# Where the residual is added: transfer transposes after each half, or TensorE transposes at the end

## The edit

The residual block after the shared expert goes, and so do its buffers. After both halves, a new loop adds the residual for all 16 tiles: GpSimd's queue loads `xf` into three buffers on a semaphore of its own (the first three loads wait only for the loads of the projection back), TensorE transposes `acc` in f32 into PSUM, VectorE adds from PSUM, and SyncE stores. The sum is no longer rounded to bf16 on the way.

```diff
@@ emit_ffn_phase
-    accb = [ab.take(1024), ab.take(1024)]
-    tb = [ab.take(1024), ab.take(1024)]
-    xb2 = [af.take(1024), af.take(1024)]
-    ob = [af.take(1024), af.take(1024)]
...
-            if shared and RESID:
-                for j in range(m * 8, m * 8 + 8):
-                    x_tok = sch.emit("sync", ... xb2[sl] <- xf tile j)
-                    cast_tok = sch.emit("vector", ... accb[sl] <- acc tile j)
-                    dt_tok = sch.emit("sync", do_dt, ...)      # 8 x dma_start(transpose=True)
-                    add_tok = sch.emit("vector", ... ob[sl] <- tb[sl] + xb2[sl])
-                    st_tok = sch.emit("sync", ... out tile j <- ob[sl])
@@ build_nc
+        s_xl = en(nc.semaphore("s_xl"))
@@ after emit_ffn_phase(...)
+            fence_f = sch.fence()
+            af.reset_to(2048)
+            xb2 = [af.take(1024) for _ in range(3)]
+            ob = [af.take(1024), af.take(1024)]
+            xb2_free = [[uv_tok], [uv_tok], [uv_tok]]
+            ob_free = [list(fence_f), list(fence_f)]
+            rtr_free = [list(fence_f), list(fence_f)]
+            for j in (range(OWN_T) if RESID else ()):
+                sl = j % 2
+                xsl = j % 3
+                x_tok = sch.emit("gpsimd", lambda e, j=j, xsl=xsl: e.dma_start(
+                    out=xb2[xsl], in_=xf[j * 128:(j + 1) * 128, :]),
+                    waits=xb2_free[xsl], inc=s_xl, inc_k=16)
+                def do_trr(e, j=j, sl=sl):
+                    r = None
+                    for dc in range(8):
+                        r = e.transpose(ps[:, sl * 1024 + dc * 128: sl * 1024 + (dc + 1) * 128],
+                                        acc[:, dc * OWN + j * 128: dc * OWN + (j + 1) * 128],
+                                        idf_sb)
+                    return r
+                tr_tok = sch.emit("tensor", do_trr, waits=fence_f + rtr_free[sl], inc=s_t)
+                o_tok = sch.emit("vector", lambda e, sl=sl, xsl=xsl: e.tensor_add(
+                    ob[sl], ps[:, sl * 1024:(sl + 1) * 1024], xb2[xsl]),
+                    waits=[tr_tok, x_tok] + ob_free[sl], inc=s_v)
+                rtr_free[sl] = [o_tok]
+                xb2_free[xsl] = [o_tok]
+                st_tok = sch.emit("sync", lambda e, j=j, sl=sl: e.dma_start(
+                    out=out[j * 128:(j + 1) * 128, :], in_=ob[sl]),
+                    waits=[o_tok], inc=s_st, inc_k=16)
+                ob_free[sl] = [st_tok]
```

More of the change, by code:

```diff
@@ L157, in emit_ffn_phase @@
     t_sb = [af.take(512), af.take(512)]
-    accb = [ab.take(1024), ab.take(1024)]
-    tb = [ab.take(1024), ab.take(1024)]
-    xb2 = [af.take(1024), af.take(1024)]
-    ob = [af.take(1024), af.take(1024)]
-    env["resid_state"] = dict(accb_free=[(), ()], tb_free=[(), ()],
-                              xb2_free=[(), ()], ob_free=[(), ()])
     for dc in range(8):
@@ L292, in emit_ffn_phase @@
             expert_fence = comb_tok[7]
-            if shared and RESID:
-                rs = env["resid_state"]
-                xf = env["xf"]; out = env["out"]
-                for j in range(m * 8, m * 8 + 8):
[L297 to L324, removed]
 def build_nc(debug_stage=4):
@@ L399, in build_nc @@
         s_w = en(nc.semaphore("s_w"))
-        sch = Sched([s_t, s_v, s_s, s_ld, s_st, s_w])
+        s_xl = en(nc.semaphore("s_xl"))
+        sch = Sched([s_t, s_v, s_s, s_ld, s_st, s_w, s_xl])
         sch.own(s_t, "tensor"); sch.own(s_v, "vector"); sch.own(s_s, "scalar")
@@ L465, in build_nc @@
                      waits=fence, inc=s_st, inc_k=16)
-            sch.emit("sync", waits=[sch.tok(s_st), sch.tok(s_ld), sch.tok(s_w)])
+            sch.emit("sync", waits=[sch.tok(s_st), sch.tok(s_ld), sch.tok(s_w), sch.tok(s_xl)])
             sch.finalize()
@@ L861, in build_nc @@
                 w1b=w1b, w2b=w2b, w3b=w3b, ws1b=ws1b, ws2b=ws2b, ws3b=ws3b,
-                precast_tok=precast_tok, xf=xf, out=out))
+                precast_tok=precast_tok))
+            fence_f = sch.fence()
+            if not RESID:
+                fence_f = fence_f
+            af.reset_to(2048)
+            xb2 = [af.take(1024) for _ in range(3)]
+            ob = [af.take(1024), af.take(1024)]
+            tr_free2 = list(fence_f)
+            xb2_free = [[uv_tok], [uv_tok], [uv_tok]]
[24 more added lines that the diff above has]
+                ob_free[sl] = [st_tok]
         if debug_stage < 4:
```

## What the kernel has to compute

```python
x = L0_attn_qz                      # (2, 8192, 1024) f32
xn = _layernorm(x, axis=-1)
x = x + _L0_attn_ref(xn, ternary_factor_u, ternary_factor_v) \
      + _L0_ffn_ref(xn, Wr, rb, W1, W2, W3, Ws1, Ws2, Ws3)

def _L0_attn_ref(qz, u, v):         # 16 heads of 64
    qz_u = heads(qz @ u.T * SCALE); qz_v = heads(qz @ v.T * SCALE)
    qh = sigmoid(einsum('bcsr,bctr->bcst', qz_u, qz_v))
    qh_v1 = einsum('bcst,bctr->bcsr', qh, qz_v)
    qh_v2 = einsum('bcst,bcsr->bctr', qh, qz_u)
    return (rows(qh_v1) @ u + rows(qh_v2) @ v) * SCALE

def _L0_ffn_ref(x, ...):            # 8 experts, top 2, and a shared one
    # w_full: softmax over the two best of the 8 logits, zero elsewhere
    h = (x @ W1[e]) * silu(x @ W3[e]);  out = sum_e w_full[e] * (h @ W2[e])
    return out + ((x @ Ws1) * silu(x @ Ws3)) @ Ws2
```

## Baseline

| | before |
|---|---|
| three timed runs (us) | 11528.82, 11807.02, 11929.56 |
| median (us) | 11807.02 |
| the profiled execution's own time (us) | 11602.99 |
| its span, slowest core (us) | 11601.2 |
| spans of the eight cores (us) | 11397.2 to 11601.2 |
| granted TensorE clock of the cores | 0.822 to 0.839 |
| TensorE busy (us) | 9567.0 (82%) |
| ScalarE busy (us) | 4735.1 (41%) |
| VectorE busy (us) | 1300.0 (11%) |
| mean transfer rate (GB/s) | 55 |

### One profiled run, no edit

The page is one execution under the profiler, slowest core; times in us unless marked ns, Lnnn a source line. Parts: engine busy times, 40 slices in busy tenths (PEclk is TensorE's granted clock), DMA queues, the critical chain, the costliest instruction groups (busy, mean ns, idle before and its releaser), DMA issues.

```text
span 11601.2 us, 93231 instructions; the slowest of 8 cores (11397.2 to 11601.2 us)
## 1 busy us (share of the span) xinstructions
PE 9567.0 (82%) x35504; PEld 2978.6 (26%) x35504; DVE 1300.0 (11%) x2161; ACT 4735.1 (41%) x4795; POOL 24.5 (0%) x50
## 2 busy tenths in 40 slices
PE   2000667779999999999999999998999994999995
PEld 1000333321112222122221211223344442444442
DVE  1000333320000000000000000001122221222221
ACT  0000111126568997579996975891000100100000
POOL 0000000000000000000000000000000000000000
PEclk7555888877578998589996975898899997999997
DMA  9999222220000000000000000001233333333332
GB/s 120 111 112 110 73 69 69 73 62 9 15 10 17 17 17 17 9 17 17 17 17 9 17 17 9 17 9 50 75 97 99 87 98 89 89 95 95 91 98 87
DMA packets 747276, 639.52 MB, mean 55 GB/s; under 512 B 299736, under 2 KB 631640, under 8 KB 741216
## 3 DMA queue, kind: packets, MB, share of 16 engines
q1 hardware_dynamic: 739456, 511.90, 15.8%
q0 software_dynamic: 7392, 121.65, 9.6%
HBM read 671.24 MB, written 197.13 MB: 75 GB/s over the span
## 4 chain that ended last, share of the span: by engine, by line
PE 53%; ACT 28%; another core or an unknown queue 8%; issue 3%; DMA 3%; DVE 3%; SPq 1%; ACTq 0%; DVEq 0%
ACT arena_b L800 27%; PE ps L219 9%; PE ps L774 9%; PE ps L225 9%; PE ps L793 8%; PE ps L264 8%; PE ps L595 4%; PE ps L623 4%; DMA arena_f<-xf 2%; SPq L308 1%; DVE arena_f L282 1%; ACT arena_f L516 1%; PE ps L843 1%; PE ps L847 1%
## 5 line engine op out<-in xcount | busy, mean ns | idle before, releaser
L800 ACT ACTIVATE arena_b<-ps 128x1024 bf16<-128x1024 f32 x4096 | 4188.6, 1024 | 1157.3 <-PE ps L793 979.9
L774 PE MATMUL ps<-arena_b 128*64 128x512 bf16 x8192 | 2975.2, 451 | 8.9 <-ACT arena_b L800 6.8
L793 PE MATMUL ps<-arena_b 64*128 64x512 bf16 x8192 | 2891.7, 439 | 38.6 <-ACT arena_b L800 26.8
L234 ACT ACTIVATE arena_b<-ps 128x1024 bf16<-128x1024 f32 x288 | 295.0, 1024 | 3055.5 <-PE ps L225 3055.4
L219 PE MATMUL ps<-arena_b 128*128 128x512 bf16 x4608 | 1102.7, 395 | 190.0 <-DMA arena_b<-w3b 163.5
L569 PE MATMUL ps<-idb_sb,arena_b 128*128 128x128 bf16 x512 | 64.7, 306 | 1447.7 <-ACT arena_b L560 1182.9
L774 PEld LDWEIGHTS ps<-arena_b 128*64 128x64 bf16 x8192 | 609.8, 115 | 2155.4 <-issue 2150.2
L264 PE MATMUL ps<-arena_b 128*128 128x512 bf16 x4608 | 1030.4, 387 | 50.9 <-DVE arena_b L237 47.7
L225 PE MATMUL ps<-arena_b 128*128 128x512 bf16 x4608 | 1065.8, 385 | 0.0
L793 PEld LDWEIGHTS ps<-arena_b 64*128 64x128 bf16 x8192 | 471.2, 97 | 2124.3 <-issue 2117.9
L516 ACT ACTIVATE arena_f<-arena_f 128x1024 f32<-128x1024 f32 x64 | 67.6, 1057 | 1836.2 <-DMA arena_f<-xf 1760.7
(11 more groups left out here) (70 smaller groups left out, 1230.8 us busy)
## 6 DMA issues: line engine op xcount, KB each, us to landing
arena_b<-w2b SPq DMA_DIRECT2D x128, 1024.0 KB
arena_b<-w1b SPq DMA_DIRECT2D x128, 512.0 KB
arena_b<-w3b SPq DMA_DIRECT2D x128, 512.0 KB
arena_f<-xf SPq DMA_DIRECT2D x80, 512.0 KB
w1b<-w POOLq DMA_DIRECT2D x8, 4096.0 KB, 448.0
w2b<-w POOLq DMA_DIRECT2D x8, 4096.0 KB, 485.6
w3b<-w POOLq DMA_DIRECT2D x8, 4096.0 KB, 524.5
zu_fm<-arena_b SPq DMA_DIRECT2D x16, 1024.0 KB, 4.6
```

Source lines behind the costliest of these rows:

```text
L234: si_tok = sch.emit("scalar", lambda e, pp=pp, wsl=wsl: e.activation(sl_sb[wsl], ps3[pp], AF.Silu), waits=[mm_tok] + sl_free[wsl], inc=s_s)
L774: r = e.matmul(qh_ps[p0:p0 + 64, sgg * 512:(sgg + 1) * 512], tmbuf[sl][:, t * 64:(t + 1) * 64], A_sb2[tp2][b][:, sg * 512:(sg + 1) * 512], ...
L793: r = e.matmul(psc[b][:, sg * 512:(sg + 1) * 512], fmbuf[r0:r0 + 64, t * 128:(t + 1) * 128], ownbuf[r0:r0 + 64, sgg * 512:(sgg + 1) * 512] ...
L800: sig_tok[(t, b)] = sch.emit("scalar", lambda e, b=b, tp2=tp2: e.activation(A_sb2[tp2][b], psc[b], AF.Sigmoid), waits=[sc_tok] + list(last ...
```

## Forecast, written ahead of the run

Bound: a TensorE chain through the expert passes, standing nearly still during both residual writes. Saving 142 between the halves and 46 at the end, 188 us of 11601.2, gave about 11413; likeliest median 11450, between 11320 and 11680.

## On the chip

Change in run time: -1.7%.

| | before | after |
|---|---|---|
| median of 10 runs (us) | 11663.53 | 11428.66 |
| fastest of 10 runs (us) | 11519.02 | 11326.35 |
| span of the profiled execution, slowest core (us) | 11601.2 | 11330.3 |
| spans of its eight cores (us) | 11397.2 to 11601.2 | 11219.5 to 11330.3 |

The changed kernel is faster: 0.9833 of the time before, with a 95% interval from 0.9773 to 0.9893. The ratio leaves out executions that were disturbed, with a lower clock on one die; the medians of the table contain them.

A forecast was written before the change was run, and what follows sets the result against it.

The forecast's parts named there:

- The wait between the halves: First matmul of the second half: its 143.42 us wait, against 1.11 at an ordinary boundary, goes; about 142 us saved.
- The final residual: At the end: sixteen tiles of 5.5 us, load and store on two queues, 90 us against 136, so 46 saved.
- TensorE's transposes: In the residual at the end: eight per tile at 344 ns, 2.8 us, overlapping with the transfers.
- The lost rest: Second half without a pause: clock 0.85 instead of 0.98, about 265 us lost, span about 11680 us; slower: 0.03.
- The likeliest median: Whole kernel: 11450 us, a little above the 11413 us from the profiled run, as runs before spread to 11930 us.

## Review

### Why the prediction was right

**The main cause.** The kernel became faster by about 199 us per core, 1.7%, because sixteen tiles of residual, each 17 us of load, transfer transposes, add and issue of the store, one after the other, became sixteen tiles of 5 us. With eight of them between the halves and eight at the end, the old kernel stood 142 + 136 = 278 us; the new one stands 2 + 77 = 79 us. Of the 12 us per tile, 10.9 were the eight transfer transposes, issued 1.24 us apart. With TensorE's transposes but the loads put back on the stores' queue the final residual still took only 94 to 104 us.

**The wait between the halves.** The prediction took 142 us away there, from the first matmul's wait of 143.42 us against 1.11 at an ordinary boundary. It was right: the wait is 1.33 us now, and 140 us less on the cores measured. But the place is not where this gain comes from, although the prediction's sum could be read so. With the new way of working left in the old place, the wait was 44 to 47 us and the final residual 33 to 37, together 77 to 84 us where the changed kernel has 78 to 81. Each tile between the halves that is moved to the end is paid there. This is read from the stretches of the profiled executions; the whole times of that kernel, by medians 0.993 of those before, are too few to show it.

**The final residual.** The prediction had sixteen tiles of 5.5 us, 90 us in all, bounded by a load and a store on two queues, each waiting for the one before it and both sharing the transfer engines. The bound was right and the size a little high: 5.07 us per tile and 76 to 79 us. So the end gave back 59 us, where 46 were forecast. The term was built from a load of 4.2 us plus something for sharing, which is no measurement of sharing. With the loads left out after the third tile, a store took 2.64 us and a tile 2.75; with loads, about 5. So sharing nearly doubles the store in this order, but not in every one: with the loads put back on the stores' queue, 0.43 us behind each store, the stores took 2.9 us. Nor is it a limit of the rate, which was 209 GB/s with the transfer engines busy 0.67 of the time: the last two stores, which don't wait for each other, took 2.62 and 2.63 us although they were issued 1.29 us apart, and so moved 1048576 B in 3.93 us, 267 GB/s. What sets the pace is that each store waits until the one before it has landed. Of the old tile the prediction named 4.2 us of load and 9.79 us of transposes, 14 of 17 us; the 9.79 are the issues alone, and the last transpose landed 10.9 us after the first issue. The Trainium skill, page "DMA: Bandwidth & Descriptors", section "Issuing engines are not separate DMA queues", says that transfers from all engines run on the same transfer engines and that another issuing engine saves only issue time. The store's 2.64 us alone and 5 us beside a load agree with the first part. As to the second part, the second queue here also let a load start before the add was through, and that order was worth about 20 us of the final residual (94 to 104 us with one queue, 76 to 79 with two).

**TensorE's transposes.** The prediction took 2.8 us per tile from transposes of 344 ns, and said that they vanish behind the transfers. They took 1.7 us (27.1 us for all 128, which overlap), and the trace has TensorE waiting between the tiles. This held.

**The lost rest.** The strongest way to a slower time was that the second half, without the pause before it, would run at a granted clock of 0.85 and lose about 265 us. (Its 1750 us held 136 us of residual; a second half of 1607.5 us would lose 246 by the same ratio.) The 0.85 came from the first half of core 7 of the kernel before. In the same stretch, with no such pause ahead of it either, six other cores had 0.96 to 0.98, and only core 6 was as low, at 0.86; core 1 by windows (length; busy time of TensorE, its weight loads, VectorE, ScalarE, GpSimd; granted clock; transfer share; GB/s):

```profile
8000.00:8600.00 600.00, 568.84 (x2583) 253.42 (x2582) 140.64 (x170) 53.26 (x52) 0.00 (x0) 0.98 0.32 96
```

So the old profile itself spoke against the rest as the cause. The loss didn't happen on six cores of the changed kernel, where the second half took 1602 to 1604 us as before (1602.5 to 1607.5). On cores 0 and 1 it took 1676.5 and 1681.2. The second half of core 0 and of core 4 of the changed kernel, in the same columns:

```profile
9541.00:11144.00 1603.00, 1529.90 (x6653) 669.11 (x6651) 352.18 (x414) 147.34 (x144) 0.00 (x0) 0.93 0.30 90
```

```profile
9541.00:11144.00 1603.00, 1516.97 (x6785) 680.88 (x6923) 363.73 (x431) 147.32 (x144) 0.00 (x0) 0.98 0.31 94
```

Core 0 had 0.93 and lost about 74 us; core 4 had 0.98. The kernel before shows a loss of that kind too, in the first half, after no such change: 1703.2 and 1688.7 us on its cores 6 and 7, where the others took about 1625. Whether the pause has a part in where the loss falls stays open: three profiled kernels without it (the changed one, that with only three loads, that with the loads on the stores' queue) had a longer second half on 4 of 24 cores, and two with a pause of 142 or 45 us on none of 16. The first half, which comes ahead of any pause, was longer on 4 of the 40 cores too. The loss was 36 to 79 us in those four cases, and far from the 265 us that would have turned the outcome.

**The likeliest median.** The prediction took 188 us, 1.6%, off the profiled run, which gave 11413 us, and put the median a little above that, at 11450 us, for the spread of the runs before; 11428.66 us was measured. That it came so near is in part luck. The profiled run that it started from held 64 us of another loss: the first half of its slowest core took 1688.7 us, where six other cores took 1623.6 to 1629.7. Its span fell by 271 us, from 11601.2 to 11330.3, of which 202 are the change. The measured median lies above that span because some of the ten executions took longer, up to 11992.41 us.

### What to carry to other kernels

A stretch in which the busiest engine stands still is priced by what one step of it costs times the steps, wherever it stands; look in the chain for the step's longest piece (here eight transfer transposes of a 128x128 tile, 11 us) before moving the stretch. When the step is a load and a store, measure them side by side, as the price of one alone (here a store of 2.64 us) is not its price beside the other (about 5), and look at which transfer waits for another to land. Here loads that come earlier, and stores that needn't wait for each other, are the next things to try: without thirteen of the sixteen loads this residual took 46 us in place of 77. What the loads would cost where they went, and what stores side by side would bring over all sixteen tiles, no run shows. In a kernel whose executions differ by more than the change is worth, compare the stretch itself, core by core, and not single times.

### What the runs showed of the hardware

A part of the spread of the times comes from before the part that was changed. In the attention stage of every profile, TensorE's granted clock falls to one half for a while, on some cores for longer than on others. Three stretches of 250 us of the changed kernel's core 6, with the columns of the windows above:

```profile
2750.00:3000.00 250.00, 247.89 (x742) 49.61 (x740) 2.29 (x1) 189.51 (x186) 0.00 (x0) 0.79 0.10 19
3000.00:3250.00 250.00, 249.17 (x517) 39.80 (x516) 0.00 (x0) 131.51 (x130) 0.00 (x0) 0.51 0.05 10
...
3500.00:3750.00 250.00, 247.60 (x916) 57.00 (x916) 2.29 (x1) 233.94 (x230) 0.00 (x0) 1.00 0.10 20
```

At 0.51, the lower of the two levels (1.2 GHz), TensorE shows busy for 249.17 of 250 us, with 517 matmuls, and ScalarE is busy for only 131.51; at 1.00 (2.4 GHz) it does 916. The 399 matmuls that are missing are 109 us of work at the higher level. The Trainium skill, page "TensorE: Matmul & The Clock Gate", section "Part 1: The HAM clock gate (the "warmup" mystery)", has the lower level as the state of an idle engine, which activity releases. In these rows the engine had been at work, busy for 247.89 of the 250 us before, and still ran at the lower level. What it was that lowered the clock, no run here shows.

The cores enter the feed-forward stage at times that lie in steps, and the later ones have had the lower clock: in the changed kernel core 6 entered at 8025.6 us after a mean granted clock of 0.81 from 1500 to 7800 us, core 4 at 7916.0 after 0.83. In the kernel with its loads on the stores' queue the entries are at 7877 to 7890 us on four cores, 7985 to 7990 on three, and 8093 on one. A step is about 105 us, more than half of what the change brings, and the slowest of eight cores makes the time. Runs of the changed kernel at 11331.87 and 11439.43 us would fit one such step more on the slowest core; of the second there is no profile, nor is there one of the longest executions.

Another loss, of 36 to 180 us, comes to two neighbouring cores together: cores 6 and 7 of the kernel before in the first half (1703.2 and 1688.7 us, where about 1625 is usual), cores 0 and 1 of the changed kernel in the second (1676.5 and 1681.2, where about 1602 is usual) and, with only three loads, the same two there (1640.3 and 1637.7), cores 2 and 3 of the kernel with the new way in the old place in the first (1804.7 and 1783.5). What causes it, no run here shows.
